# Filler matmuls redistributed in a gated scan with attention, and one weight copy moved from ScalarE to VectorE

### What does this kernel compute?

```python
def step(h, z_t):                                  # 32 steps, one after the other
    gate = sigmoid(h @ Wh.T + z_t @ Wz.T + b)
    h_new = tanh(h * (1 - alpha) + gate * z_t)
x = x + hs                                         # [128, 32, 128]

X = concatenate([cond broadcast, x])               # features
Q1, K1 = cond @ Wq1 + bq1, cond @ Wk1 + bk1        # the same for all steps
Q2, K2 = x @ Wq2 + bq2, x @ Wk2 + bk2
V = X @ Wv + bv
A = softmax(Q2 K2' * s) - alpha * softmax(Q1 K1' * s)
x = x + A @ V
```

### Which lines change?

The fillers at the very start go from 24 to 22, those before the first gate from 4 to 2, and those in the first step from 9 large and 5 small ones to 2 large and 12 small ones. The two groups of eight small fillers behind the scan are dropped. A small filler is put ahead of each v projection of an odd step up to 27, and each of the two groups ahead of the late q projections gets a fifth. VectorE instead of ScalarE copies Wz, in the middle of its splitting of b.

```diff
-    WARM_X, WARM_GATE, WARM_SETUP, WARM_STEP, SMALL = 24, 4, 9, 1, 16
-    QUIET_Q, WARM_QUIET, WARM_END = 25, 4, 8
+    WARM_X, WARM_GATE, WARM_SETUP, WARM_STEP, SMALL = 22, 2, 2, 1, 16
+    QUIET_Q, WARM_QUIET = 25, 5
@@ ScalarE
             z_copy(0)
 
-            act.wait_ge(w_turned, 1)
-            act.activation(WzT[:, :], ps_w[0], ACT.Copy).then_inc(wz_ready, 1)
             act.wait_ge(w_turned, 2)
             act.activation(WhT[:, :], ps_w[1], ACT.Copy).then_inc(wh_ready, 1)
@@ VectorE
             dve.wait_ge(b_split, 3)
             dve.tensor_copy(b_rest[:, 1, :], b_parts[QUAD:QUAD + 1, :]).then_inc(b_split, 1)
+            dve.wait_ge(w_turned, 1)
+            dve.tensor_copy(WzT[:, :], ps_w[0]).then_inc(wz_ready, 1)
             dve.wait_ge(b_split, 4)
@@ TensorE, project_v
                 if t < T - V_LAG and t % 2 == 0:
                     keep_warm(WARM_STEP, bank[5 - t % 2][:, 3 * P:4 * P])
+                elif t < T - V_LAG:
+                    keep_warm(WARM_STEP, bank[5 - t % 2][0:SMALL, 3 * P:4 * P], SMALL)
@@ TensorE, the scan
                 if t == 0:
                     turn_x(PAIR)
                     keep_warm(WARM_SETUP, bank[3])
-                    keep_warm(5, bank[3][0:SMALL, :], SMALL)
+                    keep_warm(12, bank[3][0:SMALL, :], SMALL)
@@ TensorE, behind the scan
             project_q(T - 3, PAIR, ps_q_late)
-            keep_warm(WARM_END, bank[0][0:SMALL, :], SMALL)
             project_v(T - 2)
...
-            keep_warm(WARM_END, bank[0][0:SMALL, :], SMALL)
             pe.wait_ge(q_kept, T)
```

### What did one profiled run look like?

How to read it: one execution, slowest core, us unless ns; L and a number is a source line. 1 busy time by engine, 2 the same in 40 slices (tenths; PEclk the granted TensorE clock), 3 DMA queues, 4 the chain that set the end, 5 groups by cost and what they waited for, 6 DMA issues and landing times.

```text
span 77.5 us, 2841 instructions
## 1 busy us (share of the span) xinstructions
PE 68.5 (88%) x998; PEld 60.4 (78%) x998; DVE 54.3 (70%) x266; ACT 50.7 (65%) x198; POOL 40.3 (52%) x126
## 2 busy tenths in 40 slices
PE   5999999999999999999999999999994989597300
PEld 6989999999999989989998999898773868475100
DVE  0275698888888898898898988888843787423400
ACT  3256677879899989899798797896822025253300
POOL 6902546556756685766567566657500588700000
PEclk9999999999999999999999999999999999999995
DMA  0678710123422522622623322111123100639972
GB/s 6 190 160 290 187 50 0 49 51 103 115 48 58 170 40 49 157 63 43 151 65 47 56 52 48 34 50 54 36 71 48 33 0 8 189 92 266 283 199 71
DMA packets 11599, 7.13 MB, mean 92 GB/s; under 512 B 1201, under 2 KB 10674, under 8 KB 11586
## 3 DMA queue, kind: packets, MB, share of 16 engines
q1 hardware_dynamic: 11346, 6.76, 34.0%
q0 software_dynamic: 96, 0.07, 0.8%
q10 hardware_dynamic: 144, 0.13, 0.5%
HBM read 2.76 MB, written 2.10 MB: 63 GB/s over the span
## 4 chain that ended last, share of the span: by engine, by line
PE 87%; issue 4%; ACT 1%; DVE 1%; ACTq 0%
PE bank L601 21%; PE bank L587 12%; PE bank L636 11%; PE bank L622 11%; PE bank L566 6%; PE bank L735 6%; PE bank L722 6%; PE bank L580 5%; PE bank L715 4%; PE bank L592 2%; DVE x_nat L541 1%; ACT q_all L342 1%; ACT zT L324 0%; PE bank L674 0%; PE bank L677 0%
## 5 line engine op out<-in xcount | busy, mean ns | idle before, releaser
L601 PE MATMUL bank<-hT,WhT 128*128 128x64 f32 x124 | 24.6, 280 | 0.0
L287 POOL TENSOR_TENSOR x1T<-zT,hT 128x128 f32<-128x128 f32 x31 | 14.1, 456 | 15.3 <-ACT hT L335 15.2
L601 PEld LDWEIGHTS bank<-hT,WhT 128*128 128x128 f32 x124 | 18.6, 189 | 2.4
L449 DVE SCALAR_TENSOR_TENSOR gz<-bank,zT 128x64 f32<-128x64 f32 x64 | 14.3, 224 | 5.1 <-ACT bank L330 2.8
L281 POOL COPY x_by_group<-x1T 128x64 f32<-128x64 f32 x64 | 16.1, 310 | 2.7 <-DVE x1T L501 0.8
L335 ACT ACTIVATE hT<-bank 128x64 f32<-128x64 f32 x64 | 14.3, 223 | 5.0 <-DVE bank L452 4.5
L452 DVE TENSOR_TENSOR bank<-leak_h,gz 128x64 f32<-128x64 f32 x64 | 15.0, 235 | 2.2
L342 ACT ACTIVATE q_all<-bank,qk_sb 128x128 f32<-128x128 f32 x32 | 15.1, 479 | 0.3 <-PE bank L622 0.3
L330 ACT ACTIVATE bank<-bank 128x64 f32<-128x64 f32 x64 | 13.3, 208 | 2.9 <-PE bank L601 2.0
L587 PE MATMUL bank<-zT,WzT 128*128 128x128 f32 x64 | 14.2, 303 | 0.1
L636 PE MATMUL bank<-wv_sb,x1T 128*128 128x129 f32 x64 | 14.0, 300 | 0.0
(11 more groups left out here) (94 smaller groups left out, 76.4 us busy)
## 6 DMA issues: line engine op xcount, KB each, us to landing
v_rows<-v_nat SPq DMA_DIRECT2D x32, 64.0 KB
x_nat<-in_x_dram SPq DMA_DIRECT2D x7, 256.0 KB, 3.8
out_dram<-x_nat SPq DMA_DIRECT2D x6, 256.0 KB, 2.6
out_dram<-x_nat SPq DMA_DIRECT2D x4, 128.0 KB, 2.7
x_nat<-in_x_dram SPq DMA_DIRECT2D x2, 128.0 KB, 2.4
W_sb<-in_L_cond_W_dram ACTq DMA_DIRECT2D x1, 128.0 KB, 2.7
wq_sb<-in_L_cond_Wq_dram SPq DMA_DIRECT2D x2, 64.0 KB, 2.9
wk_sb<-in_L_cond_Wk_dram SPq DMA_DIRECT2D x2, 64.0 KB, 2.8
```

The source lines that it names most:

```text
L287: pool.tensor_tensor(x1T[:, t, :], zT[:, t, :], hT[:, t, :], ALU.add).then_inc(x1_ready, 1)
L449: dve.scalar_tensor_tensor(out=half(gz, c), in0=ps_th[c], scalar=1.0, in1=half(zT[:, t, :], c), op0=ALU.add, op1=ALU.mult).then_inc(gz_rea ...
L601: pe.matmul(of_step(ps_u[c], t), WhT[:, :], half(last, c), start=False, stop=True, skip_group_check=True).then_inc(u_ready[c], 1)
```

### How fast was the old version?

| what | value |
|---|---|
| median of two runs | 80.13 us (79.54 to 80.72) |
| profiled execution, its own time | 79.29 us |
| span in the trace | 77.5 us |
| TensorE busy | 68.5 us, 88% |
| VectorE busy | 54.3 us, 70% |
| ScalarE busy | 50.7 us, 65% |
| share of TensorE in the chain of waits | 87% |
| mean granted TensorE clock | 0.989 |

### What did the forecast say?

The prediction took TensorE to bound the scan, its chain of waits running through it almost unbroken. Terms -0.2 + 0.05 + 0.25 = +0.1 us gave a likeliest time of 79.8 us, range 79.0 to 80.9.

### What happened to the run time?

Run time went up by 2.1%.

The changed kernel takes 80.96 us (median of 11 executions, 80.0 to 84.76) where the kernel before takes 79.81 us (median of 10, 78.44 to 80.72). The ratio is 1.021 with a 95% interval of 1.0128 to 1.0291: slower by about 1.6 us (0.021 of the 79 us or so of the executions compared), where nothing to speak of had been forecast.

The account below looks back on a forecast made before the run.

Parts of the forecast that it names:

- the price of a small filler: Small fillers added in odd scan steps and the quiet part: 0.03 us each, 16 x 0.03 = 0.5 us if TensorE never waits.
- That slack takes up half: In the scan, the recurrence leaves TensorE some slack in each pair of steps, so half of 0.5 us is charged: +0.25 us.
- 0.2 us back from the shorter first step: First step, on the chain: seven of fourteen fillers shrink from 0.06 to 0.03 us, giving back 7 x 0.03 = 0.2 us.
- The copy of Wz, the bias later by 0.24 us, the gate by 0.0 to 0.1: Setup: VectorE's copy pushes the end of b's split from 4.91 to about 5.15 us; first gate later, say +0.05 us.
- The fillers of the start cost nothing: Two fewer fillers at the very start and two before the gate only wait for the loads and Wz; no time charged.
- Nothing from the fillers behind the scan: Behind the scan, the sixteen small fillers wait on x1 and ScalarE's q anyway; taking them out returns about 0.0 us.
- The strongest way to end slower: Before the scores, TensorE pauses 0.3 us longer twice, clock halves, attention takes 3 us more: 82.9 us; slower by over 2%: 0.07.
- the term of the small fillers: 14 small fillers in odd scan steps and two in the quiet part, charged at +0.25 us in the sum.

### Why was the prediction wrong?

The main cause of the slowdown is the 14 fillers of 16 columns that the change puts between matmuls of 128 columns in the scan. Put alone into the kernel before, they give 80.46 us against 79.53, ratio 1.0244 (1.0027 to 1.0461); the changed kernel without them, and with four small fillers in place of five ahead of the late q projections, is at 1.0072 (0.9992 to 1.0153). From the first z copy inside the scan to the start of the last state's tanh, the kernel before takes 48.42 us (6.53 to 54.95) and with them alone 50.18 us (6.97 to 57.15), 1.76 us more, 0.13 us for each of the 14.

- **The step that failed: the price of a small filler.** It was read from a group of eight in a row, 0.25 us over 8, so 0.03 us each, and half of 16 x 0.03 was charged: +0.25 us. That is what a small filler costs behind another small one. A lone one between 128-column matmuls moves the next weight load back by 0.24 us (0.36 from load to load where it was 0.12), because its load begins only 0.16 us after the load before it has ended, while a load of full width follows on at once. The Trainium skill, page "TensorEngine Tiling (Array Packing)", section Key Properties, says that changing the tiling mode drains TensorE. The traces agree for columns: the lone load of 16 columns begins 0.15 us after the matmul before it has begun (44.05 to 44.20 us), where one of 128 columns begins together with that matmul, and the step from 128 to 32 columns at the second chunk of the scores leaves 0.17 us idle before and after the change. For rows they show only that the bias matmul with 96 of 128 rows stands between full ones without a gap. A warning of it stood in the rows that were used: the eight small ones had 0.33 us of idle time ahead of them, which the prediction's price leaves out.
- **That slack takes up half: right as an average only.** 14 x 0.24 = 3.4 us were put on TensorE and 1.76 us came out, about half. But in most pairs of steps 0.06 to 0.09 us of the 0.24 came out, and in the three with the first attention's small matmuls 0.23 to 0.27 us, the whole of it. That it came to half is in part luck.
- **0.2 us back from the shorter first step: right.** With the copy of Wz on ScalarE, so that only fillers differ there, the block went from 1.15 to 0.92 us.
- **The copy of Wz, the bias later by 0.24 us, the gate by 0.0 to 0.1: about right, not settled by times.** From the arrival of b to the last piece of the split it is 1.65 us before (3.26 to 4.91) and 1.93 us after (3.35 to 5.28), 0.28 us more. Two kernels with the larger start and the 14 small fillers, one with the copy on ScalarE and one with it on VectorE, begin to turn the next x at 6.33 and 6.34 us, though full pace came 0.09 us earlier in the second. With the copy put back on ScalarE in the changed kernel the ratio is 1.0125 (0.9989 to 1.0262) beside 1.021; the intervals overlap.
- **The fillers of the start cost nothing: not in every execution.** The prediction had the two fewer at the very start and the two fewer before the gate only wait. With the start's fillers restored the ratio stayed at 1.0209, so none of the 2% was seen to come from them. But with the start reduced 11 of 33 executions took more than 83 us, with the larger start none of 54, and three traces of such long executions show half pace until 16.3 to 20.5 us.
- **Nothing from the fillers behind the scan: right as far as the scores.** From the last x1 to the scores it is 1.40 us in both traces. The strongest way to end slower, a clock that falls in that pause, did not happen: the second chunk of the scores is issued 1.46 us after the first in both (56.68 to 58.14, and 63.06 to 64.52).

With the measured terms the sum is 1.76 + 0.1 - 0.2 = about 1.7 us, and the ratio gives 1.6 us. So close a match is partly luck. From the last x1 to the end it is 22.2 us before, 21.7 us with the small fillers alone and 20.6 us in the changed kernel's trace, and between the first and the last of these most of the difference is pauses of TensorE in the scores and outputs, together about 2.8 and 1.5 us, that the traces put down to nothing (the longest before ends at 59.78 us, after 1.10 us). The stated range of 79.0 to 80.9 us missed 80.96 us by a little and the likeliest time of 79.8 us by 1.2 us; the term of the small fillers alone came out 1.5 us above its forecast (1.76 against 0.25).

A first theory after the result, that TensorE came to full pace later because the start had fewer large fillers, was wrong for the 2%: with the start's fillers restored the kernel took 80.97 us, ratio 1.0209 (1.0124 to 1.0293). Large fillers of 128 columns in the same 14 places gave 1.0064 (0.9998 to 1.0131), which shows that neither the place nor the work of a filler is what costs, but its width. A moving operand of one column on weights of full width leaves no gap in the kernel before, so the width that counts is that of the weights.

### What carries over to other kernels?

Price a small instruction in the surroundings it will stand in, not from a run of its like: here it cost 0.03 us in a row of eight of its width, and 0.24 us of TensorE's queue when alone between wide ones. If a filler matmul has to go between full-width matmuls, keep its weights at their width; the large one cost 0.06 us. Idle time ahead of a group of odd-shaped instructions, and a releaser whose result they do not read, is a hint that the shape itself is waited for. And look at the long executions too: a median and a ratio of the usual ones do not show that some executions got 3 to 5 us longer.

### What did the runs show of the hardware?

A weight load that narrows from 128 columns to 16 or 32 does not run under the matmul before it as one of full width does. In the traces before and with the small fillers alone it begins 0.07 us before the end that the trace gives for that matmul, whatever stands there, so the idle time on the load side depends on the neighbour: 0.16 to 0.17 us ahead of each lone small filler and of the second chunk of the scores, 0.33 us behind the late q projection with its 256 columns (load at 54.96 us, matmul to 55.03 us), and 0.07 us behind a matmul of 64 columns, ahead of the four small ones at 49.51 us. The ends of matmuls are modelled.

The granted clock cannot be taken from the views for the first microseconds. The traces' records of it begin at 4.03 us in the kernel before and at 16.54 us in the changed kernel; for the time ahead of them the views print 1.00, while the matmuls go at the lower of two levels of pace. In the kernel before the 24 fillers of 128 columns at the very start take 2.48 us of weight loads, 0.10 us each, and one costs 0.06 us in the scan: 128 columns at 1.2 GHz are 0.107 us, at 2.4 GHz 0.053 us. The fp32 transposes of the setup begin 0.21 to 0.22 us apart in the changed kernel (3.75, 3.97 and 4.18 us), and 0.12 us apart at the upper level (7.08 and 7.20 us with the copy of Wz put back).

Full pace is reached at 4.03 and 4.62 us in the kernel before and with the large fillers in the odd steps, but at 5.71 us with the small ones there, where the start is the same, and at 5.62 us with the start's fillers restored. With the reduced start it is reached at 4.74 us with the copy of Wz put back, at 16.54 and 20.48 us in two executions of the changed kernel and at 16.29 us without the 14 small fillers. The three executions with the late rise took 83.1 to 86.1 us, the one with the early rise 80.7 us. TensorE was busy nearly all the time before the late rise (15.5 of 16.5 us in the changed kernel). The counts, 11 of 33 long executions against none of 54, point to the start's fillers. With the copy of Wz put back one of four was still long (86.78 us), so the copy alone is not the cause. Which of them matter, and why the rise then comes so late, stays open: no run took the start apart.
